# Direct final values from the table scan of an alignment path search, with the difference pass split between VectorE and GpSimd

## The edit

The table holds, per column, the column at which the path enters the row. Before, the scan computed `state = is_left * state - best`, where `best` had been multiplied by `is_left - 1` in a pass of its own. Now the flag is inverted (1 where the path does not come from the left), all positions are divided by 2T = 512 so that they are smaller than 1, and the scan computes `state = min(state + flag, best)`: at flag 1 the sum is above `best`, and at flag 0 the state stays, as the positions grow along the row. The masking pass is gone. The scan runs in two pieces, rows 10 to 19 and then rows 0 to 9. GpSimd takes the differences of rows 10 to 14 after the first piece; VectorE takes those of rows 15 to 19 and 0 to 9 after the second, and then waits for GpSimd. The loads into the tables' buffers wait for both. ScalarE makes the scaled positions at the start of the block and scales the bounds back where it copies them anyway.

```diff
@@ -120,6 +120,9 @@
         cost_in = [sem(f"cost_in{g}") for g in range(NG)]
         table_init = sem("table_init")
         tables_done = sem("tables_done")
+        steps_ready = sem("steps_ready")
+        entry_done = sem("entry_done")
+        jumps_done = sem("jumps_done")
         path_done = sem("path_done")
         bounds_mm = sem("bounds_mm")
         bounds_ready = sem("bounds_ready")
@@ -568,6 +571,7 @@
             entry = shared[:, 2 * RG * T:3 * RG * T]
             picked = sw("picked", [P, 2, T])
             path = sw("path", [P, RG + 1])
+            steps = sw("steps", [P, T])
             lo_hi = sw("lo_hi", [P, 2, RP])
             bounds = sw("bounds", [RP, 2, NB])
             wq_rows = sw("wq_rows", [P, NPH, C])
@@ -588,6 +592,11 @@
             x1b = x1_d.rearrange("(b t p) c -> b p t c", b=NB, t=NT)
             x2b = x2_d.rearrange("(b t p) c -> b p t c", b=NB, t=NT)
             acc3 = acc[:, :].rearrange("p (r w) -> p r w", w=W)
+            best3 = best[:, :].rearrange("p (r t) -> p r t", t=T)
+            left3 = is_left[:, :].rearrange("p (r t) -> p r t", t=T)
+            entry3 = entry[:, :].rearrange("p (r t) -> p r t", t=T)
+            SCALE = 2.0 * T
+            MID, END = RG // 2, 3 * RG // 4
             ps_dn = [bank[5 + i][:, :].rearrange("p (k c e) -> p k c e", k=CC, c=2) for i in range(2)]
             by_parity = table_d[0:NK * NK].rearrange("(h j b) w -> b h j w", b=2, j=NK // 2)
 
@@ -614,6 +623,7 @@
                     sp.dma_start(one(x2b, b), x2_sb[:, par]).then_inc(x2_out[par], 16)
 
                 sp.wait_ge(tables_done, 1)
+                sp.wait_ge(jumps_done, 1)
                 for i in range(4):
                     some = slice(8 * i, 8 * (i + 1))
                     for b in range(2):
@@ -644,6 +654,12 @@
                 pool.memset(path[:, :], 0.0)
                 pool.drain()
                 pool.nop().then_inc(table_init, 1)
+
+                pool.wait_ge(entry_done, 1)
+                pool.tensor_copy(best3[:, MID:END, 0:1], entry3[:, MID:END, 0:1])
+                pool.tensor_tensor(best3[:, MID:END, 1:T], entry3[:, MID:END, 1:T], entry3[:, MID:END, 0:T - 1], ALU.subtract)
+                pool.drain()
+                pool.nop().then_inc(jumps_done, 1)
                 pool.wait_ge(bounds_ready, 1)
 
                 def masks(b, par):
@@ -659,6 +675,7 @@
 
             @block.scalar
             def _(act):
+                act.activation(steps[:, :], iota[:, :], ACT.Copy, scale=1.0 / SCALE).then_inc(steps_ready, 1)
                 act.wait_ge(keymap_mm, 1)
                 for i in range(4):
                     kc = act.activation(keymap[:, i // 2, (i % 2) * 512:(i % 2 + 1) * 512], ps_key[i][:, :], ACT.Copy)
@@ -667,7 +684,7 @@
                     act.wait_ge(dnT_mm, q + 1)
                     act.activation(dnT[:, :, 2 * q:2 * q + 2, :], ps_dn[q % 2], ACT.Copy).then_inc(dnT_ready, 1)
                 act.wait_ge(bounds_mm, 1)
-                act.activation(bounds[:, :, :], ps_bounds[:, :, :], ACT.Copy).then_inc(bounds_ready, 1)
+                act.activation(bounds[:, :, :], ps_bounds[:, :, :], ACT.Copy, scale=SCALE).then_inc(bounds_ready, 1)
 
                 def std(b, par):
                     act.wait_ge(var2_ready, b + 1)
@@ -762,37 +779,35 @@
 
 
 
-                best3 = best[:, :].rearrange("p (r t) -> p r t", t=T)
-                left3 = is_left[:, :].rearrange("p (r t) -> p r t", t=T)
-                entry3 = entry[:, :].rearrange("p (r t) -> p r t", t=T)
-                dve.tensor_tensor(left3, acc3[:, 1:, 0:T], best3, ALU.is_lt)
+                dve.tensor_tensor(left3, acc3[:, 1:, 0:T], best3, ALU.is_ge)
                 dve.tensor_tensor(entry3, acc3[:, 0:RG, 0:T], acc3[:, 0:RG, 1:W], ALU.is_le)
+                dve.wait_ge(steps_ready, 1)
                 dve.drain()
-                dve.scalar_tensor_tensor(out=best3, in0=entry3, scalar=-0.75,
-                                         in1=iota[:, None, :].to_broadcast([P, RG, T]), op0=ALU.mult, op1=ALU.add)
+                dve.scalar_tensor_tensor(out=best3, in0=entry3, scalar=-0.75 / SCALE,
+                                         in1=steps[:, None, :].to_broadcast([P, RG, T]), op0=ALU.mult, op1=ALU.add)
                 dve.drain()
-                dve.scalar_tensor_tensor(out=best[:, :], in0=is_left[:, :], scalar=-1.0, in1=best[:, :],
-                                         op0=ALU.add, op1=ALU.mult)
-                dve.drain()
-                dve.tensor_tensor_scan(entry[:, :], is_left[:, :], best[:, :], 0.0, ALU.mult, ALU.subtract)
-
-
-                dve.drain()
-                dve.tensor_copy(best3[:, :, 0:1], entry3[:, :, 0:1])
-                dve.tensor_tensor(best3[:, :, 1:T], entry3[:, :, 1:T], entry3[:, :, 0:T - 1], ALU.subtract)\
-                    .then_inc(tables_done, 1)
-
+                for lo, hi in ((MID, RG), (0, MID)):
+                    rows = slice(lo * T, hi * T)
+                    dve.tensor_tensor_scan(entry[:, rows], is_left[:, rows], best[:, rows], 0.0, ALU.add, ALU.min)
+                    dve.drain()
+                    dve.nop().then_inc(entry_done, 1)
+                for lo, hi in ((END, RG), (0, MID)):
+                    dve.tensor_copy(best3[:, lo:hi, 0:1], entry3[:, lo:hi, 0:1])
+                    last = dve.tensor_tensor(best3[:, lo:hi, 1:T], entry3[:, lo:hi, 1:T], entry3[:, lo:hi, 0:T - 1],
+                                             ALU.subtract)
+                last.then_inc(tables_done, 1)
+                dve.wait_ge(jumps_done, 1)
 
                 def climb(q, r, t, par):
 
-                    dve.scalar_tensor_tensor(out=picked[q, par, :], in0=iota[q, :], scalar=path[q, bass.ds(r + 1, 1)],
+                    dve.scalar_tensor_tensor(out=picked[q, par, :], in0=steps[q, :], scalar=path[q, bass.ds(r + 1, 1)],
                                              in1=best[q, bass.ds(t, T)], op0=ALU.is_le, op1=ALU.mult,
                                              accum_out=path[q, bass.ds(r, 1)])
                     dve.drain()
                 for g in range(NG - 1, -1, -1):
                     q, rows = slice(NB * g, NB * (g + 1)), min(RG, S2 - RG * g)
                     if g == NG - 1:
-                        dve.memset(path[q, rows:rows + 1], float(T - 1))
+                        dve.memset(path[q, rows:rows + 1], (T - 1) / SCALE)
                     else:
                         dve.tensor_copy(path[q, RG:RG + 1], path[NB * (g + 1):NB * (g + 2), 0:1])
                     dve.drain()
```

## The program it belongs to

```python
def _dtw_cost(D):
    row0 = jnp.cumsum(D[0])
    def row_step(prev_row, d_row):
        first = d_row[0] + prev_row[0]
        def col_step(left, inp):
            d_ij, up, diag = inp
            r = d_ij + jnp.minimum(jnp.minimum(up, left), diag)
            return (r, r)
        ...

def _backtrack(R, T1, T2):
    def step(carry, _):
        i, j, done = carry
        cd = jnp.where((i > 0) & (j > 0), R[i - 1, j - 1], BIG)    # indices cut to 0 and up
        cu = jnp.where(i > 0, R[i - 1, j], BIG)
        cl = jnp.where(j > 0, R[i, j - 1], BIG)
        choice = jnp.argmin(jnp.stack([cd, cu, cl]))
        ni = jnp.where(choice <= 1, i - 1, i)
        nj = jnp.where((choice == 0) | (choice == 2), j - 1, j)
        ...

def _align_one(small, large):
    R = _dtw_cost(_pairwise_euclidean(small, large))
    i_idx, j_idx, valid = _backtrack(R, 77, 256)
    return jnp.zeros((256, d)).at[j_idx].add(small[i_idx] * valid[:, None])

x = _layernorm(x + _L0_attn_ref(...))
x = _layernorm(x + jax.vmap(_align_one)(ctx_1024, x))
x = _layernorm(x + _L0_ffn_ref(...))
```

## Baseline

| | |
|---|---|
| time before, median of 3 runs | 2917.5 us (2917.36 to 2917.92) |
| profiled execution: its own time, its span | 2916.79 us, 2915.0 us |
| granted TensorE clock, mean | 0.954 of full speed |
| busy: TensorE, VectorE, GpSimd, ScalarE | 2654.6, 2219.8, 877.4, 734.3 us |

### Profiler output for the unedited kernel

The page is one execution under the profiler, slowest core; times in us unless marked ns, Lnnn a source line. Parts: engine busy times, 40 slices in busy tenths (PEclk is TensorE's granted clock), DMA queues, the critical chain, the costliest instruction groups (busy, mean ns, idle before and its releaser), DMA issues.

```text
span 2915.0 us, 104470 instructions
## 1 busy us (share of the span) xinstructions
PE 2654.6 (91%) x43108; PEld 2296.2 (79%) x43108; DVE 2219.8 (76%) x7508; ACT 734.3 (25%) x1274; POOL 877.4 (30%) x700
## 2 busy tenths in 40 slices
PE   6961168799999999999999999999999999999996
PEld 5851146688888888888888888888888888888895
DVE  5668966877777777777777777777777888877754
ACT  4740024322222222222222222222222222222210
POOL 1330065233333233323332333233333333333332
PEclk9985579999999999999999999999999999999997
DMA  5550337400000000000000000000000000000000
GB/s 175 174 164 16 57 113 183 71 13 13 13 11 10 13 13 10 13 14 13 14 13 14 13 14 13 14 13 14 13 14 13 14 13 13 14 13 13 10 10 12
DMA packets 84639, 99.52 MB, mean 34 GB/s; under 512 B 6189, under 2 KB 74702, under 8 KB 84046
## 3 DMA queue, kind: packets, MB, share of 16 engines
q1 hardware_dynamic: 84190, 92.94, 11.4%
HBM read 65.13 MB, written 27.79 MB: 32 GB/s over the span
## 4 chain that ended last, share of the span: by engine, by line
PE 81%; issue 1%; DVE 1%; ACT 0%; POOL 0%; DVEq 0%; ACTq 0%; POOLq 0%
PE bank L1037 32%; PE bank L1071 31%; PE bank L1055 9%; PE bank L1008 8%; PE bank L1023 1%; PE bank L995 1%; DVE hot L1254 0%; DVE shared L1266 0%; POOL hot L974 0%; ACT L1156 0%; ACT gelh L1156 0%; ACT x2T L1137 0%; DVEq L1275 0%; ACT xnT L1129 0%; DVEq L1286 0%
## 5 line engine op out<-in xcount | busy, mean ns | idle before, releaser
L974 POOL TENSOR_TENSOR hot<-hot,valsT 128x512 f32<-128x512 f32 x512 | 732.8, 1450 | 1663.8 <-DVE hot L1254 1663.8
L1037 PE MATMUL bank<-x2T,shared 128*64 128x128 f32 x16384 | 952.3, 274 | 1.6 <-ACT gelh L1156 1.4
L1037 PEld LDWEIGHTS bank<-x2T,shared 128*64 128x64 f32 x16384 | 890.6, 137 | 23.6 <-issue 8.7
L1254 DVE TENSOR_TENSOR hot<-places,valsT 128x1024 f32<-128x1024 f32 x512 | 654.3, 1319 | 0.2 <-issue 0.2
L1071 PE MATMUL bank<-up,shared 64*128 64x256 f32 x4096 | 448.9, 378 | 1.5 <-DVE shared L1266 1.5
L1071 PE MATMUL bank<-up,gelh 64*128 64x256 f32 x4096 | 446.4, 377 | 0.0
L1071 PEld LDWEIGHTS bank<-up,shared 64*128 64x128 f32 x4096 | 396.6, 188 | 58.9 <-issue 11.4
L1071 PEld LDWEIGHTS bank<-up,gelh 64*128 64x128 f32 x4096 | 395.2, 187 | 56.2 <-issue 11.5
L1055 PE MATMUL bank<-hot 64*64 64x64 f32 x16384 | 303.9, 224 | 33.3 <-POOL hot L974 17.0
L1055 PEld LDWEIGHTS bank<-hot 64*64 64x64 f32 x16384 | 268.7, 137 | 82.0 <-issue 82.0
L1266 DVE TENSOR_TENSOR shared<-bank,shared 128x512 f32<-128x512 f32 x256 | 164.9, 686 | 176.4 <-PE bank L1055 176.0
(11 more groups left out here) (147 smaller groups left out, 2163.3 us busy)
## 6 DMA issues: line engine op xcount, KB each, us to landing
x_scratch<-x_sb SPq DMA_DIRECT2D x64, 256.0 KB, 2.1
xT_sb<-in_xT SPq DMA_DIRECT2D x32, 256.0 KB, 2.8
x_sb<-in_x SPq DMA_DIRECT2D x32, 256.0 KB, 2.8
x_again<-x_scratch SPq DMA_DIRECT2D x32, 256.0 KB, 2.7
x_tile<-x_scratch SPq DMA_DIRECT2D x32, 256.0 KB, 3.7
up<-in_table SPq DMA_DIRECT2D x2, 4096.0 KB, 36.5
yo<-x_scratch SPq DMA_DIRECT2D x32, 256.0 KB, 2.8
out_y<-yo SPq DMA_DIRECT2D x32, 256.0 KB, 2.1
```

Of the source, the lines that this page charges most:

```text
L974: pool.tensor_tensor(lo, lo, valsT[:, par, 2, TQ * q:TQ * (q + 1), None].to_broadcast([P, TQ, NK]), ALU.mult).then_inc(gated_ready, 1)
L1037: mm = pe.matmul(ps_h[q % 2][half(c), i, :], dnT[:, k, lo // 2, half(lo % 2)], x2T[:, par, k, c, :], start=(k == 0), stop=(k == CC - 1))
L1254: dve.tensor_tensor(hot[:, q % SLOTS], places[:, None, None, :].to_broadcast([P, 2, TQ, NK]), valsT[:, par, 0:2, TQ * q:TQ * (q + 1), None ...
```

## On the chip

Run time stayed within half a per cent, down by 0.15%.

| | before | after |
|---|---|---|
| median of 20 runs | 2917.98 us (2915.9 to 2927.0) | 2913.47 us (2911.75 to 2920.42) |
| ratio after to before | | 0.9985, 95% interval 0.9978 to 0.9991 |
| profiled execution: its own time, its span | 2916.79, 2915.0 us | 2914.01, 2912.3 us |
| first comparison over 5120 columns starts | 304.00 us | 305.94 us |
| memset that begins the climb starts | 342.62 us | 339.97 us |

The medians are 4.5 us apart, 0.15%. In the traces the stretch in which the tables are built is 38.62 - 34.03 = 4.59 us shorter, and everything behind it is as long as before, so the stretch accounts for the difference.

What follows compares the result with a forecast made beforehand. VectorE, alone building the tables and climbing the rows, was taken to set the end while TensorE waits. Savings of 5.57 + 1.38 - 0.2 - 0.3 - 0.1 = 6.35 us gave 2911.2 us, range 2908 to 2914.8.

Steps and rivals of the forecast that it cites:

- VectorE alone sets the end here, and what it saves passes through: Table building and climb: VectorE works alone, TensorE waits 17.4 us for its path; savings before the climb reach everything behind.
- The masking pass is worth 5.57 us: Table building on VectorE: removing the masking pass saves 5.57 us, from its start to that of the scan.
- The new operators cost nothing, and the split of the scan costs 0.3 us: Scan on VectorE: add and min keep the old pace; cutting it in two costs 0.3 us with drain and signal.
- GpSimd takes its quarter of the differences inside the second scan piece, so 1.38 us less 0.2 for the second issue and 0.1 for an empty wait is gained: Difference pass: VectorE keeps 15 of 20 rows, saving 1.38 us, less about 0.2 for second copy and issue, 0.1 for waiting.
- the forecast saving of 6.35 us: Table building, whole change: 5.57 + 1.38 - 0.2 - 0.3 - 0.1 = 6.35 us, 0.22% of the time.
- GpSimd needs 2.5 to 3.6 us: GpSimd's 1275 difference columns: estimated 2.5 to 3.6 us, from 512 columns squared in 1.04, done within second piece and following passes.
- The clock of TensorE may shift the result, at worst to a slower kernel of 2919 us: Feed-forward block filling: half-speed stretch lasts 16 us longer, costs 8 us, kernel ends at 2919 us; chance of slower 0.03.

## Looking back

### Why the prediction was right on the direction and wrong on GpSimd's share

The main cause of the measured outcome: removing the masking pass shortens the table stretch by 5.52 us (measured with it removed alone, 38.62 to 33.10 us), and cutting the scan in two to give a quarter of the difference pass to GpSimd takes about 1 us of that back (0.93 us on top of the removal, 0.98 us when done alone; of the latter 0.34 are the cut of the scan and 0.64 what VectorE loses behind it). These parts are read from one trace of each kernel. The whole change leaves 34.03 us, 4.59 less than before, and the median time fell by 4.5 us, from 2917.98 to 2913.47 us, a ratio of 0.9985 (0.9978 to 0.9991).

The prediction was 2911.2 us with a range of 2908 to 2914.8, which holds the measured time. It gave 0.62 to "faster by over 0.2%", which did not come about, and 0.35 to "within 0.2%", which did. The measured time lies 2.3 us above the forecast: 1.8 us of that is saving that did not come, and 0.5 is the kernel before, 2917.5 us when the forecast was made and 2917.98 over 20 runs. The range, over 3 us wide to each side, was wide enough to hold a sum whose GpSimd part had the wrong sign. Point by point:

- *VectorE alone sets the end here, and what it saves passes through.* Right. From the start of the climb to the end the kernel took 2572.38 us before and 2572.33 after, and TensorE still waited for VectorE's path, 17.4 us before and 17.1 after.
- *The masking pass is worth 5.57 us.* Right. It measured 5.52 us alone.
- *The new operators cost nothing, and the split of the scan costs 0.3 us.* Right. A whole scan of add and min took 10.82 us like the old one, and the cut scan took 11.23 us up to the next operation instead of 10.89, so 0.34.
- *GpSimd takes its quarter of the differences inside the second scan piece, so 1.38 us less 0.2 for the second issue and 0.1 for an empty wait is gained.* Wrong, and it is the step that failed. From the first copy to the climb VectorE took 6.26 us (333.71 to 339.97) instead of 5.62 (337.00 to 342.62): a loss of 0.64 where a gain of 1.08 was forecast. That 1.72 us is nearly all of the gap between the forecast saving of 6.35 us and the 4.59 of the traces.
- *GpSimd needs 2.5 to 3.6 us.* Its work was in fact shorter, 2.31 us with nothing beside it, below the estimate. What was missing in the sum was not a price but a collision. With VectorE's second scan piece running, GpSimd's pass showed 7.49 us: it was held until the scan ended, 5.4 us, and ran for the last 2.1. VectorE's next operation was then held in turn, so that a copy of 5 columns took 2.02 us where it takes 0.17. With the scan cut into three, GpSimd's pass showed 4.82 us and the last scan piece, of 1280 columns, 4.66 us, of which 2.68 lay behind the end of GpSimd's pass. With the subtraction put first it took 3.33 us instead of 1.47. In each case the two engines worked one after the other, which is what the overlap had been meant to avoid.
- *The clock of TensorE may shift the result, at worst to a slower kernel of 2919 us.* It did not. The 20 us window in which the feed-forward block fills had a granted clock of 0.75 both before and, moved 2.6 us earlier with the work, after, and the rest behind the stretch was no longer than before.

The trace of the kernel before had shown the same turns, in the feed-forward block and on other buffers than the tables (each line from a narrow window of its own; `bank` is PSUM, all else is SBUF):

```profile
709.90 1.22 DVE L1254 TENSOR_TENSOR hot<-places,valsT 128x1024 f32<-128x1024 f32 x1
710.16 1.86 POOL L974 TENSOR_TENSOR hot<-hot,valsT 128x512 f32<-128x512 f32 x1 [38.62 <-DVE hot L1254]
711.64 0.68 DVE L1266 TENSOR_TENSOR gelh<-bank,gelh 128x512 f32<-128x512 f32 x1
711.98 1.04 POOL L974 TENSOR_TENSOR hot<-hot,valsT 128x512 f32<-128x512 f32 x1
712.23 1.87 DVE L1254 TENSOR_TENSOR hot<-places,valsT 128x1024 f32<-128x1024 f32 x1
```

GpSimd's product of 512 columns shows 1.86 us where it began inside a VectorE pass with two inputs in SBUF, and 1.04 where it began beside a VectorE product with one input in PSUM. VectorE's pass of 1024 columns shows 1.87 us instead of 1.22 where it began inside GpSimd's product. This holds over the whole trace: all 257 products that began inside such a pass took 1.85 to 2.02 us and ended 0.90 us after it, the 129 that began beside a product with an input in PSUM took 1.03 to 1.04, and the 99 passes of VectorE that began inside GpSimd's product ended 1.08 us after it. So it is not the tables' common buffers that set the turns. The 1.04 us from which the prediction priced GpSimd is the time of a product that nothing holds back.

The Trainium skill, in "SBUF — State Buffer", section "Who interferes with whom", describes this: a VectorE instruction with two SBUF inputs contends with a GpSimd instruction that reads SBUF, and the pair of ports that the two engines share is "an exclusive lock". The traces agree for the scan and the subtraction, which have two inputs each: 7.49 us for GpSimd behind a scan piece of 5.51, 4.82 behind a piece half as long, and 3.33 us instead of 1.47 for the subtraction behind GpSimd. The same section names copies among the operations that can use the shared ports, when their operands meet certain conditions, and here the copy of 5 columns was held for 1.85 us (2.02 less 0.17).

The forecast saving of 6.35 us was 0.22% and lay just above the 0.2% that separates "faster" from "no change"; the measured 0.15% lies below it. The miss on GpSimd decided that: with a sum of 4.6 us the likelier of the two would have been "within 0.2%".

### What to carry to other kernels

Before moving part of a VectorE pass to GpSimd "beside" other VectorE work, look at what VectorE runs meanwhile: where GpSimd read SBUF and VectorE's operation had two inputs there, the two took turns here and nothing overlapped; beside a VectorE operation with one of its inputs in PSUM, GpSimd was not held. In the first case the move costs its signals and the GpSimd pass itself (2.31 us for a quarter that VectorE does in 1.47), and here it was worth less than leaving the work where it was. In a profile, read a GpSimd or VectorE operation that is several times longer than its size explains by its end: if it ends a fixed time after the other engine's operation (0.90 us in the 257 cases of the kernel before), it waited inside its own row, which no idle or wait column shows. Where the same operation stands many times in a trace, compare its shortest and its usual time before you price it.

### What the runs showed of the hardware that was not expected

- GpSimd's subtraction of 128 x 1275 took 2.31 us alone, 7.49 us when issued 0.12 us into a VectorE scan of 2560 columns (5.51 us), and 4.82 us when issued into one of 1280 columns.
- A VectorE scan of 128 x 1280 columns took 4.66 us when it came behind a waiting GpSimd pass, and a copy of 128 x 5 took 2.02 us instead of 0.17. In the trace both are busy time of their own engine, with no wait shown.
- A GpSimd product of 128 x 512 took 1.03 to 1.04 us beside a VectorE product with one input in PSUM, the same as with nothing beside it, and 1.85 to 2.02 us when it began inside a VectorE pass with two inputs in SBUF.
- The waiting GpSimd pass went ahead of the next VectorE operation each time. After the second scan piece of the change, which ended at 333.60, that operation started in the trace at 333.71, behind a drain and a signal, and was held from there on.
